# Four graph layers in one software pipeline: own buffers per layer, a shared pool of PSUM tiles and another order of steps

### Which function is being tuned?

```python
x = layernorm(x + L0(x, adj))        # 2 rounds: exp((h Wl h^T | h Wr h^T)/temper) * adj, row sums, @ (h Wlin + b), norm, relu
x = layernorm(x + L1(x, adj, adj))   # attention, 12 heads of 32, scores + 2*adj, softmax, @ V, @ Wo + bo
x = layernorm(x + L2(x, adj))        # 2 rounds: softmax(h h^T/temper) * adj, normalised; upper @ hl + diag * hs + lower @ hr, norm, relu
x = layernorm(x + L3(x, adj))        # attention as L1, scores + adj
```

### What does the change do?

L0 and L2 get their own `ht`, `h_l`, `gated`, `exp_adj` and `small`; L1 and L3 get their own `neg_max` and `small`. To make room for that, z lies in `h_l`, L0's logits and their exp in `gated`, `t32` in `m_all` or `h_s`, the residual of attention is summed in place in its input, and L3 writes its result into its own input `x3`. The four PSUM tiles form one pool: `PLACES` fixes the tile of each step, and TensorE waits for the last reader of the step that had the tile before. Semaphores are kept for each layer. The walk is replaced by one in which the layers lie up to three turns apart. The stack copies have the same form as before, with one head after the other; their place in the order changes. The core of the diff:

```diff
-LAG = {"L0": 0, "L1": 0, "L2": 1, "L3": 2}
+PLACES = {
+    0: "L0.H1 L3.S1 L0.C1 L2.hr0 L3.S3 L3.X3 L3.T L2.hl1 L2.hs1 L0.mL0 L0.U0 L0.H0 L1.P0 L3.K",
+    1: "L0.U1 L2.S0 L2.hl0 L2.C0 L3.X2 L3.P1 L2.hr1 L3.Y L1.S1 L1.X1 L1.S2 L0.C0 L1.X3 L3.V L1.Y",
+    2: "L2.I L3.S2 L2.X0 L1.I L1.Q L2.T0 L0.I L1.S0 L0.mR0 L1.X0 L1.S3 L3.Q L1.P1 L0.mL1",
+    3: "L3.S0 L3.X0 L2.hs0 L3.X1 L3.P0 L1.K L2.S1 L2.X1 L2.C1 L1.V L3.I L1.X2 L0.T0 L1.T L0.mR1",
+}
 WALK = """
-    -L2:C0.norm -L2:T0 -L1:Q.lo -L2:T0.relu -L3:P1.out -L2:T0.hi -L1:K -L3:T -L1:K.hi -L2:T0.lo -L1:Q.stack_hi
...
-    L3:I.hi -L1:S3.max L0:C0 -L1:xb L3:I.lo -L3:Y.norm -L1:X2 L0:C0.ctx -L1:X2.hi -L1:S3.exp L0:C0.stats L3:Q
-    L0:C0.root L3:Q.hi -L1:X2.lo -L1:X3 L0:C0.shift L0:C0.norm L0:T0 L3:Q.lo -L1:X3.hi L0:T0.relu L0:T0.hi L3:K
...
-    L3:K.lo -L1:T -L1:T.hi -L1:T.lo L0:mL1.hi L0:mR1 L0:mL1.lo L0:mR1.hi L3:K.stack_lo L0:mR1.lo L3:xb -L1:Y
-    L3:V -L1:Y.res L3:S0 -L1:Y.stats L3:V.out L0:U1 -L1:Y.root -L1:Y.shift L3:S0.add -L1:Y.norm L3:V.hi
-    L3:S0.max -L1:store L0:U1.mask L3:S1 L0:H1 L3:S0.exp L0:U1.add L3:S1.add L2:I L0:U1.exp L3:S1.max L3:V.lo
...
+    ---L3:V.hi -L0:mR1.hi --L1:Y.res --L1:Y.stats --L1:Y.root --L1:Y.shift --L1:Y.norm -L0:mR1.lo -L0:H1 ---L3:S0
+    --L2:I ---L3:S0.add -L0:H1.out ---L3:S0.max --L2:I.hi --L2:I.lo -L0:U1 -L0:U1.mask ---L3:S1 ---L3:S2
...
+    -L1:S3.exp -L1:P0 L0:C0.stats --L3:Q -L1:X3 -L1:X2 L0:C0.root --L3:Q.hi -L1:P0.out -L1:X3.hi L0:C0.shift
+    -L1:X2.hi -L1:X3.lo --L3:K --L3:Q.stack_hi L0:C0.norm --L3:K.hi --L3:K.stack_hi -L1:X2.lo L0:T0 --L3:Q.lo
+    L0:T0.relu --L3:K.lo -L1:P1 --L3:V -L1:P1.out --L3:K.stack_lo L0:T0.hi -L1:T L0:T0.lo --L3:V.out -L1:T.hi
+    L0:mL1 -L1:T.lo L0:mL1.hi -L1:Y L0:mL1.lo --L3:Q.stack_lo L0:mR1
 """
...
-        x_out = {"L0": x1, "L1": x2, "L2": x3, "L3": x4}
+        x_out = {"L0": x1, "L1": x2, "L2": x3, "L3": x3}
...
+        def gnn_tiles(kind):
+            tiles = {n: sb(f"{kind}_{n}", shape, dt) for n, shape, dt in (
+                ("ht_hi", [P, C, T], F16), ("ht_lo", [P, C, T], F16), ("h_l", [P, 2, D + 1], F32),
+                ("gated", [P, 2, 2, P], F32), ("exp_adj", [P, 2, P], F32), ("small", [P, 64], F32))}
+            return {**tiles, "z": tiles["h_l"][:, :, 0:D]}
+        G = {kind: gnn_tiles(kind) for kind in ("L0", "L2")}
+        logits = G["L0"]["gated"][:, 0]
+        G["L0"]["expu"] = logits
...
-        gnn = Slots(sem("gnn_full"), [sem("gnn_evac0"), sem("gnn_evac1")], psum[0:2], ("L0", "L2"))
-        att = Slots(sem("att_full"), [sem("att_evac0"), sem("att_evac1")], psum[2:4], ("L1", "L3"))
+        ps = Tiles(sem("ps_full"), {"V": sem("ps_read_vector"), "S": sem("ps_read_scalar")}, psum)
...
+            def tile_free(kind, job, turn, *sources):
+                before = ps.user_before(kind, job, turn)
+                jobs = [before] * (before is not None) + [(kind, source, turn) for source in sources]
+                for e in "VS":
+                    counts = [ps.read_by[e].until(k, j, t) for k, j, t in jobs
+                              if LAST_READ[k][j][0] == e]
+                    if counts:
+                        pe.wait_ge(ps.read_by[e].sem, ps.read_by[e].value(max(counts), turn))
...
-                    if kind == "L2" and turn.from_on(2):
-                        act.wait_ge(att.evac("L3", "Y", turn), att.evac_at("L3", "Y", turn))
-                    normalise(g_z, g_small, x_out[kind], g_norm)
+                    if kind == "L2" and turn.from_on(1):
+                        act.wait_ge(x3_stored.sem, x3_stored.at("L3", "x", turn.before()))
+                    normalise(g["z"], g["small"], x_out[kind], g_norm[kind])
```

More of the change, by code:

```diff
@@ new lines @@
+    --L2:hl0 --L2:S0.delta --L2:S0.diag -L0:F.shift --L2:hr0.out --L2:X0 --L2:hs0.out ---L3:S1.exp ---L3:S3
+    --L2:X0.mask ---L3:X1 --L2:hl0.out -L0:F.norm ---L3:S2.max -L1:I ---L3:S3.add --L2:hr0.bias -L1:I.hi -L1:I.lo
+    --L2:C0 ---L3:X1.hi -L1:Q ---L3:X1.lo ---L3:S3.max ---L3:xb ---L3:S2.exp --L2:C0.ctx ---L3:S3.exp ---L3:P0
+    --L2:C0.stats ---L3:X2 ---L3:X3 -L1:xb L0:masks -L1:Q.hi ---L3:X2.hi ---L3:P0.out --L2:C0.root -L1:K
+    -L1:Q.stack_hi -L1:Q.lo ---L3:X3.hi --L2:C0.shift ---L3:X2.lo --L2:C0.norm --L2:T0 -L1:K.hi --L2:T0.relu
@@ new lines @@
+    ---L3:X3.lo ---L3:P1 -L1:K.lo L0:I ---L3:P1.out --L2:T0.hi ---L3:T --L2:T0.lo ---L3:T.hi --L2:S1 -L1:K.stack_hi
+    ---L3:T.lo --L2:S1.max -L1:K.stack_lo --L2:hr1 L0:I.hi --L2:S1.exp --L2:hr1.out --L2:S1.delta L0:I.lo
+    --L2:hr1.bias --L2:hl1 --L2:S1.diag ---L3:Y --L2:X1 --L2:hl1.out ---L3:Y.res --L2:X1.mask ---L3:Y.stats
+    -L1:Q.stack_lo --L2:hs1 --L2:hs1.out -L1:S1 -L1:S1.add ---L3:Y.root ---L3:Y.shift -L1:S1.max --L2:C1
+    ---L3:Y.norm -L1:S1.exp -L1:S0 --L2:C1.ctx L0:mL0 -L1:S0.add -L1:X1 L0:mL0.hi --L3:load -L1:X1.hi L0:mR0
@@ L108 @@
 MOST_BACK = max(back for _, back, _ in ORDER)
+WHERE = {(kind, step): (n, back) for n, (kind, back, step) in enumerate(ORDER)}
 LOOP_TURNS = 2
-LOOP_START = 3 + MOST_BACK + (PAIRS - 3 - MOST_BACK) % LOOP_TURNS
-TURNS = PAIRS + 2 + MOST_BACK
+LOOP_START = 1 + MOST_BACK + (PAIRS - 1 - MOST_BACK) % LOOP_TURNS
+TURNS = PAIRS + MOST_BACK
 class Turn:
@@ L120, in __init__, with before, index, last_before @@
         self.k, self.reg = k, reg
-    def before(self):
-        return Turn(self.k - 1, self.reg)
+    def before(self, n=1):
+        return Turn(self.k - n, self.reg)
     def from_on(self, k):
         return self.reg is not None or self.k >= k
-    def index(self, lag):
-        return self.k - lag if self.reg is None else self.reg + (self.k - lag)
+    def index(self):
+        return self.k if self.reg is None else self.reg + self.k
+def last_before(kind, step, turn, job):
+    n, back = WHERE[(kind, step)]
+    found = []
+    for other in ("L1", "L3"):
+        m, other_back = WHERE[(other, job)]
+        pairs_ago = other_back - back + (m > n)
+        found.append((-(pairs_ago + back - other_back), m, other, pairs_ago))
+    _, _, other, pairs_ago = max(found)
+    return other, turn.before(pairs_ago)
+def first_of(kind, *steps):
+    return min(steps, key=lambda step: WHERE[(kind, step)][::-1])
+def last_of(kind, *steps):
+    return max(steps, key=lambda step: WHERE[(kind, step)][::-1])
 class Counter:
     def __init__(self, events):
[L141 to L145, removed]
+        self.places = [(kind, event, WHERE[(kind, step)][0], WHERE[(kind, step)][1], amount)
+                       for kind, listed in events.items() for event, step, amount in listed]
     def per_turn(self):
@@ L150, in until, with value @@
     def until(self, kind, event, turn):
-        place, late = [(p, lt) for k, e, p, lt, _ in self.places if (k, e) == (kind, event)][0]
-        walked = turn.k + late - LAG[kind]
+        place, back = [(p, b) for k, e, p, b, _ in self.places if (k, e) == (kind, event)][0]
         total = 0
-        for _, _, other, other_late, amount in self.places:
-            pairs = walked - other_late + (other <= place)
+        for _, _, other, other_back, amount in self.places:
+            pairs = turn.k + back - other_back + (other <= place)
             total += amount * (pairs if turn.reg is not None else min(max(pairs, 0), PAIRS))
         return total
+    def value(self, count, turn):
+        return count if turn.reg is None else turn.reg * self.per_turn() + count
 class Signal(Counter):
@@ L166, in __init__ @@
         self.sem = sem
[L168 to L212, removed]
@@ new lines, in at, with __init__, tile, reader @@
+    def at(self, kind, event, turn):
+        return self.value(self.until(kind, event, turn), turn)
+class Tiles:
+    def __init__(self, full, read_by, tensors):
+        self.tensors = tensors
+        self.full = Signal(full, {kind: [(job, job, 1) for job in JOBS[kind]] for kind in JOBS})
+        self.read_by = {e: Signal(read_by[e], {kind: [(job, last[2:], 1) for job, last in LAST_READ[kind].items()
+                                                     if last[0] == e] for kind in JOBS}) for e in "VS"}
+        self.users = {n: sorted((WHERE[(k, j)][0], WHERE[(k, j)][1], k, j) for (k, j), p in PLACE.items() if p == n)
+                      for n in PLACES}
+    def tile(self, kind, job):
+        return self.tensors[PLACE[(kind, job)]]
+    def reader(self, kind, job):
+        return self.read_by[LAST_READ[kind][job][0]].sem
+    def user_before(self, kind, job, turn):
+        users = self.users[PLACE[(kind, job)]]
+        n = [(k, j) for _, _, k, j in users].index((kind, job))
+        for m in range(n - 1, n - 1 - (MOST_BACK + 2) * len(users), -1):
+            _, back, other, other_job = users[m % len(users)]
+            pair = turn.before(back - users[n][1] - m // len(users))
+            if turn.reg is not None or 0 <= pair.k < PAIRS:
+                return other, other_job, pair
+        return None
@@ L252, in graph_stack_kernel @@
         adj_of = {"L1": adj1, "L3": adj3}
[L255 to L264, removed]
```

(172 more changed lines are left out.)

386 lines of the change are left out of this document (173 added, 213 removed), and 8 rows, old and new, of the table LAST_READ.

### Where does the old version spend its time?

The page is one execution under the profiler, slowest core; times in us unless marked ns, Lnnn a source line. Parts: engine busy times, 40 slices in busy tenths (PEclk is TensorE's granted clock), DMA queues, the critical chain, the costliest instruction groups (busy, mean ns, idle before and its releaser), DMA issues.

```text
span 3608.2 us, 73867 instructions
## 1 busy us (share of the span) xinstructions
PE 3098.3 (86%) x27392; PEld 2305.6 (64%) x27392; DVE 2593.7 (72%) x5398; ACT 1637.1 (45%) x3413; POOL 664.9 (18%) x654
## 2 busy tenths in 40 slices
PE   3589998998988989898998898899898898989964
PEld 2466666666666666666666666666666666666643
DVE  4368777777767867777876877777776886777763
ACT  3234445444445444444444544444444544444442
POOL 0122112211111211211211211211211221111110
PEclk7799999999999999999999999999999999999986
DMA  5011111111110111111111111111111111111110
GB/s 175 24 31 33 44 28 33 41 44 36 37 44 21 38 44 43 30 43 26 34 44 44 32 41 34 29 40 44 35 38 34 30 40 44 38 35 44 27 29 22
DMA packets 244259, 142.15 MB, mean 39 GB/s; under 512 B 29312, under 2 KB 243840, under 8 KB 243840
## 3 DMA queue, kind: packets, MB, share of 16 engines
q1 hardware_dynamic: 243840, 136.70, 14.6%
HBM read 48.50 MB, written 12.58 MB: 17 GB/s over the span
## 4 chain that ended last, share of the span: by engine, by line
issue 56%; PE 19%; POOL 10%; DVE 7%; SPq 3%; ACT 3%; DMA 1%; DVEq 1%; POOLq 0%; ACTq 0%
PE ps L503 15%; POOL g_small L1210 3%; SPq L475 2%; POOL x L1226 2%; PE ps L530 1%; POOL v_lo L1220 1%; POOL m_all L1214 1%; PE ps L618 1%; POOL masks L1189 1%; DVE g_small L967 1%; DMA stack_q<-weights_t 1%; POOL a_small L1210 1%; ACT g_z L722 1%; DVE sc L1080 1%; POOL logits L1196 1%
## 5 line engine op out<-in xcount | busy, mean ns | idle before, releaser
L503 PE MATMUL ps<-w_hi,g_ht_hi 128*128 128x384 f16 x1536 | 502.5, 327 | 22.0 <-DVE g_z L925 21.2
L799 ACT ACTIVATE sc<-sc,neg_max 128x128 f32<-128x128 f32 x1536 | 474.9, 391 | 69.4 <-DVE neg_max L1067 66.1
L503 PE MATMUL ps<-w_lo,g_ht_hi 128*128 128x384 f16 x1536 | 501.4, 326 | 0.0
L503 PE MATMUL ps<-w_hi,g_ht_lo 128*128 128x384 f16 x1536 | 501.3, 326 | 0.0
L503 PE MATMUL ps<-a_ht_lo,w_hi 128*128 128x256 f16 x1152 | 345.3, 300 | 17.1 <-issue 17.1
L503 PE MATMUL ps<-a_ht_hi,w_hi 128*128 128x256 f16 x1152 | 347.1, 301 | 5.8 <-DVE a_ht_lo L892 4.6
L503 PE MATMUL ps<-a_ht_hi,w_lo 128*128 128x256 f16 x1152 | 344.3, 299 | 0.0
L503 PE MATMUL ps<-g_ht_hi,w_hi 128*128 128x256 f16 x1152 | 316.2, 274 | 7.7 <-DVE g_ht_lo L899 5.7
L751 ACT ACTIVATE pt_hi<-ps 128x768 f16<-128x768 f32 x256 | 206.1, 805 | 249.1 <-PE ps L674 249.1
L503 PE MATMUL ps<-g_ht_lo,w_hi 128*128 128x256 f16 x1152 | 316.1, 274 | 0.0
L503 PE MATMUL ps<-g_ht_hi,w_lo 128*128 128x256 f16 x1152 | 316.1, 274 | 0.0
(11 more groups left out here) (147 smaller groups left out, 8018.1 us busy)
## 6 DMA issues: line engine op xcount, KB each, us to landing
stack_q<-qk_hi SPq DMA_DIRECT2D x512, 48.0 KB, 2.0
stack_k<-qk_hi SPq DMA_DIRECT2D x512, 48.0 KB, 2.0
adj<-adj SPq DMA_DIRECT2D x128, 128.0 KB, 2.3
x<-x SPq DMA_DIRECT2D x32, 384.0 KB, 4.3
stack_q<-qk_lo SPq DMA_DIRECT2D x256, 48.0 KB, 2.0
stack_k<-qk_lo SPq DMA_DIRECT2D x256, 48.0 KB, 2.0
out<-x SPq DMA_DIRECT2D x32, 384.0 KB, 4.7
adjt<-adj_t SPq DMA_DIRECT2D x32, 128.0 KB, 3.1
```

What stands on the lines that cost most here:

```text
L503: mm = pe.matmul(tile, a(k), b(k), start=(k == 0 and n == 0), stop=(k == C - 1 and n == 2))
L799: e = act.activation(sc[:, b % 2, h, :], sc[:, b % 2, h, :], ACT.Exp, bias=neg_max[:, b, h:h + 1])
```

### How long did it take before?

| | |
|---|---|
| time, median of 3 runs | 3596.89 us (3593.73 to 3601.72) |
| span of the profiled execution | 3608.2 us |
| TensorE (PE) busy | 3098.3 us, 86% |
| VectorE (DVE) busy | 2593.7 us, 72% |
| ScalarE (ACT) busy | 1637.1 us, 45% |
| GpSimd (POOL) busy | 664.9 us, 18% |
| DMA | 142.15 MB, mean 39 GB/s |

### Faster or slower?

New time over old: 0.9568, so faster.

The kernel after takes 3441.52 us (median of 4 runs, 3439.2 to 3443.6) where the kernel before took 3595.31 us: a ratio of 0.9568, 95% interval 0.9547 to 0.9589, 153.8 us less. The profiled execution after has a span of 3441.8 us.

The account below looks back on a forecast made before the run. The prediction took TensorE to bound the kernel in the loop. Its terms summed as 3597 - 110 - 25 - 25 - 15 + 50 = 3472 us, given as 3470 us, range 3375 to 3580.

Parts of the forecast that it names:

- where the gain lies: In the loop, the 297 us in which TensorE is idle can be won; first and last stretches stay about as long.
- T0's wait: Transposes T0 of L0 and L2 waiting for ScalarE's normalised z, 136.4 us in 61 waits: 110 us of it counted as gain.
- the clock: A steadier TensorE should lift its granted clock of 0.96 in the loop a little, for 15 us.
- the work put between C0 and T0: For L0, added steps P0 and K take about 14.5 us of TensorE's time, far more than the 2.2 us waited.
- the new waits: Waits from z in h_l, the in-place residual, x3's store before L2's next norm, and fixed tiles: 50 us against the gain.
- the way to a slower kernel: VectorE in strict order holds shared tiles: 6 us in 32 pairs costs 190 us, about 3660 us; chance of slower 0.13.
- The wait of I: Transposes I waiting for a new x, 81.0 us: order mixed, more work ahead for L3, less for L2; 25 us gain.
- The wait for `m_all`: Short waits of 40.2 us, thinned by four pooled tiles and own buffers; some 25 us gain together with the stack copies.
- the stack copies: Short waits of 27.8 us, thinned by four pooled tiles and own buffers; some 25 us gain together with m_all.
- the terms for waits: In the loop: gains of 110 us at T0, 25 at I, 25 at m_all and stack copies, against 50 of new waits.

### Why was the prediction right, and where its steps missed?

**The main cause.** The time fell from 3595.31 to 3441.52 us because the new order keeps TensorE supplied where it used to wait for the normalised z of L0 and L2 ahead of the transposes T0. That wait was 136.4 us in 61 waits and is 14.1 us in 3. With T0 put back by one step (ahead of attention's K projection) in the otherwise unchanged new kernel, the wait returned, 161.0 us in 64 waits, and the time was 3712.96 us, 271 us more. A tile of its own for K, which the pool allows, is as necessary: with K in the tile that Q had just used, the order untouched, the time was 3620.39 us. Own buffers and separate semaphores with the old order, and the tiles in two pairs, gave 3658.17 us, no gain; they allow the order, they don't pay by themselves. And T0 moved behind K in the old kernel alone cost 176 us (3769.96 us), since the waits came back at K and behind T0.

**Right: where the gain lies.** The prediction looked for the gain in TensorE's idle time in the loop, the largest wait of it at T0. That held: a pair of graphs went from 107.1 to 101.9 us, and the first and last stretches stayed.

**Missed in size: T0's wait, taken as 110 us, and the clock, taken as 15 us.** The wait itself fell by 122 us, but bringing it back cost 271 us. A wait of TensorE cost more than its length here: in the old kernel, behind a wait of 2.63 us, the granted clock was 0.50 (1.2 GHz) from 1001.7 to 1005.0 us, and the matmuls there started every 0.21 us where they start every 0.11 us at the upper level. With T0 put back, 5.2 us more idle time per pair cost 8.9 us. From the old kernel to the new one TensorE's busy time fell by 52 us for the same 27392 matmuls. The Trainium skill, page "TensorE: Matmul & The Clock Gate", section "What's actually happening", describes such a gate with these two levels, by how busy the engine has been; the trace agrees, with 0.50 behind the wait and 0.99 from 1005 to 1012 us.

**Missed: the work put between C0 and T0.** C0 is the product from which z is made. The prediction took 14.5 us of TensorE's time for the attention steps P0 and K that the new order adds between C0 and T0 of L0, from mean durations of a matmul. Durations of pipelined matmuls overlap: those of K start 0.11 us apart, so K holds TensorE for 27 x 0.11 = 3.0 us, and P0 for 0.9 us (1017.22 to 1018.12 us in the new kernel). The new order did not clear the wait by a wide margin: T0 starts 0.66 us (L0) and 0.74 us (L2) behind the end of z, and taking away K's 3 us brought back 161.0 / 64 = 2.5 us per T0.

**Not in the prediction: why z was late.** In the old kernel a VectorE instruction of 128x2 values on the way to L0's z lasted 1660 ns on average, because an add of GpSimd ran beside it; in the new kernel its counterpart takes 160 ns. That is about 1.6 us of the 2.6 us that T0 of L0 waited. The new kernel has only 0.66 us to spare there, so by this estimate both the work added and the add's new place were needed for L0. No run moves the add in the old order, so how the 154 us divide between the two stays open.

**Missed in size: the new waits, taken as 50 us.** One alone took 132.5 us: X1 of L3, transposes of the softmax, waits 4.4 us in 30 of the 32 pairs for VectorE to read L2's product hs0 out of their PSUM tile. This is nearly the way to a slower kernel that the prediction had named (VectorE holding shared tiles, 6 us per pair), but the reason was not the amount of VectorE's work. Two adds of GpSimd hold VectorE's small instructions for as long as they last: 1.88 and 1.75 us where 0.29 and 0.16 us are usual. With these two adds moved and no other engine's order changed, X1 waited 1.2 us and the kernel took 3298.3 us, 143 us less.

**The rest.** The wait of I, the transposes of a new x, fell by 81.0 - 23.2 = 57.8 us, of which a tile wait took back 24.4: 33 us where 25 were counted. The wait for `m_all` fell by 24 us, but the stack copies gave nothing, 27.8 us before and 30.4 after, in 5 and 3 waits: they were not what the loop waited for.

The sum came out near (125 us forecast, 154 measured), and that was luck. Between the two profiled executions, 166 us apart, TensorE's idle time fell by 115 us, where the terms for waits come to 110, and its busy time by 52 us, where the term for the clock was 15. The idle time agrees because misses cancel: the new waits of 132.5 and 24.4 us stood for 50, and waits that were in no term went (46.5 us for `pt_lo` to 3.8, 21.2 us for the reading of L0's C products). What the pool of tiles gave beyond K was not isolated.

### What carries over to other kernels?

Price a wait of TensorE by the time per unit of work with and without it, not by its length alone: between the old kernel, the new one, the one with T0 put back and the one with the two adds moved, each microsecond of idle time cost 1.5 to 1.7 us, the rest being matmuls at the lower clock. The factor is no constant: with T0 moved in the old kernel alone, 4.3 us more idle time per pair cost 5.0 us, at an unchanged clock of 0.96. Size the work that is to cover a wait by the distance of matmul starts, and cover the whole chain on both sides: here a step moved later pushed the wait to the next consumer and uncovered one for a PSUM tile. Before and after a reordering, look at the duration of small VectorE instructions one by one; an outlier that ends with a GpSimd instruction beside it may be a collision that the order can move away, and a new order can make one.

### What did the runs show of the hardware that was not expected?

- In the new kernel a VectorE instruction on 128x2 values lasted up to 1752 ns (usual: 0.16 us) and ended within 0.03 us of the end of a GpSimd add over 128x768 values; a 128x128 one lasted 1.88 us and ended 0.16 us behind the add before it. In the old kernel another 128x2 one lasted 1660 ns on average. The Trainium skill, page "SBUF — State Buffer", section "SBUF: two separate sides", says that VectorE instructions with two SBUF inputs and GpSimd instructions that read SBUF exclude each other for the whole instruction. The held-up instructions have two SBUF inputs, and the trace agrees: with the adds elsewhere the two groups of the new kernel fell to 154 and 285 ns on average.
- GpSimd's adds kept their length: 1846 ns on average before they were moved, 1868 ns after. No loss shows on GpSimd's side.
- The granted clock was 0.50 to 0.53 behind TensorE waits of 2.27, 2.63 and 4.40 us, and 1.00 behind waits of 0.77 and 1.30 us.
